# Turning the value tiles on TensorE instead of through DRAM in a two-layer transformer kernel

## The diff under test

A projected value tile is copied from PSUM to SBUF by ScalarE, turned by four transposes on TensorE back into the same bank, and split from there. The DRAM tensor, its store and loads, the VectorE transpose and the waits that guarded the borrowed buffers go. TensorE's transposes stand behind the query projection of units 0 and 4; the two halves of the split stand at the end of the same units. In the first layer the loads of `cen_in` and `w_in` get a semaphore of their own.

```diff
-                sp.dma_start(cen_in[:], cent).then_inc(ld_ffn, 16)
-                sp.dma_start(w_in[:], ffn_w.rearrange("(c p) i -> p c i", p=P)).then_inc(ld_ffn, 16)
+                sp.dma_start(cen_in[:], cent).then_inc(ld_cw, 16)
+                sp.dma_start(w_in[:], ffn_w.rearrange("(c p) i -> p c i", p=P)).then_inc(ld_cw, 16)
...
-                pe.wait_ge(ld_ffn, 64)
+                pe.wait_ge(ld_cw, 32)
...
-                tv = sb(at, "tv", [P, S], F32)
+                vT = sb(at, "vT", [P, S], F32)
...
                         def load_next(g):
                             sp.wait_ge(wk_split, g + 1)
-
-                            reached(sp, vt_ready, PAIR * g)
...
                         def load_out(g):
                             reached(sp, wo_split, GQ * g)
-
-                            sp.sem_inc(waits_seen, 1)
-                            sp.wait_ge(vt_ready, PAIR * g + 1)
...
-                        def store_values(g, b):
-                            sp.wait_ge(v_turned, PAIR * g + (b + 1))
-                            sp.dma_start(value_d[b].rearrange("a i b k -> (a i) (b k)"), tv[:]).then_inc(v_bounced, 16)
-
-                        def load_values(g, b):
-
-                            if b == 0:
-                                reached(sp, wo_split, GQ * g)
-                            else:
-                                sp.wait_ge(wk_split, g + (1 if at_group(g, NG - 1) else 2))
-                            sp.sem_inc(waits_seen, 1)
-                            sp.wait_ge(v_bounced, 16 * (PAIR * g) + 16 * (b + 1))
-                            for b_ in range(NQD):
-                                sp.dma_start(vd[b][QD * b_:QD * (b_ + 1), :].rearrange("p (a k) -> p a k", a=NQD),
-                                             value_d[b, :, :, b_, :].rearrange("a i k -> i a k")).then_inc(v_landed, 16)
...
-                                if u in (0, 4):
-                                    store_values(g, u // 4)
...
-                                if at_group(g, 0) and u == 0:
-
-                                    sp.wait_ge(mid_stored, 16 * PAIR * TB)
-                                    sp.wait_ge(xh_2, 3)
-                                if u in (0, 4):
-                                    load_values(g, u // 4)
...
                         def k_project(g, b):
                             pe.wait_ge(wk_split, g + 1)
-                            reached(pe, v_turned, PAIR * g + b)
+                            reached(pe, vt_ready, PAIR * g + b)
...
+                        def turn_v(g, b):
+                            pe.wait_ge(v_copied, PAIR * g + (b + 1))
+                            for t in range(TB):
+                                last = nc.tensor.transpose(ps[:, BANK_K, t * P:(t + 1) * P], vT[:, t * P:(t + 1) * P], ident[:])
+                            last.then_inc(vt_full, 1)
...
                                 elif not last:
                                     q_project(g + 1, u - 6)
+                                if u in (0, 4):
+                                    turn_v(g, u // 4)
...
+                        def v_copy(g, b):
+                            act.wait_ge(v_full, PAIR * g + (b + 1))
+                            nc.scalar.activation(vT[:], ps[:, BANK_K, :], ACT.Copy).then_inc(v_copied, 1)
...
                         def v_high(g, b):
-                            act.wait_ge(v_landed, 16 * NQD * (PAIR * g) + 16 * NQD * (b + 1))
-                            reached(act, o_full, UNITS * g + GQ * (b - 1))
-                            by_quadrant = lambda v: v.rearrange("p t (a d) -> p t a d", a=NQD)
-                            nc.scalar.activation(v_last[:, b, :].rearrange("p (a d) -> p a d", a=NQD), by_tile(vd[b])[:, TB - 1],
-                                                 ACT.Copy)
-                            nc.scalar.activation(by_quadrant(V[0][:, b]), by_tile(vd[b])[:, 0:TB - 1], ACT.Copy).then_inc(vt_hi, 1)
+                            act.wait_ge(vt_full, PAIR * g + (b + 1))
+                            nc.scalar.activation(v_last[:, b, :], ps[:, BANK_K, (TB - 1) * P:], ACT.Copy)
+                            nc.scalar.activation(V[0][:, b].rearrange("p t d -> p (t d)"), ps[:, BANK_K, 0:(TB - 1) * P],
+                                                 ACT.Copy).then_inc(vt_hi, 1)
...
+                                if u == 0 and not first:
+                                    v_copy(g, 0)
                                 if u == 2:
                                     k_high(g, 1)
+                                if u == 4:
+                                    v_copy(g, 1)
...
                                 elif not last:
                                     q_high(g + 1, u - 6)
+                                if u in (0, 4):
+                                    v_high(g, u // 4)
...
                                     p_high(g, u - 1)
-                                if u in (1, 5):
-                                    v_high(g, u // 4)
...
-                        def turn_values(g, b):
-
-                            dve.wait_ge(v_full, PAIR * g + (b + 1))
-                            dve.sem_inc(waits_seen, 1)
-                            reached(dve, v_bounced, 16 * (PAIR * g) + 16 * b)
-                            nc.vector.transpose(out=tv[:].rearrange("p (b t d) -> p t b d", b=NQD, t=TB),
-                                                in_=ps[:, BANK_K, :].rearrange("p (t b j) -> p t b j", t=TB, b=NQD)) \
-                                .then_inc(v_turned, 1)
...
                             for u in range(UNITS):
-                                if u in (0, 4):
-                                    turn_values(g, u // 4)
                                 maxima(g, u)
-                                if u in (2, 6):
-                                    v_low(g, u // 4)
...
                                 elif not last:
                                     q_low(g + 1, u - 6)
+                                if u in (0, 4):
+                                    v_low(g, u // 4)
```

More of the change, by code:

```diff
@@ L321, in adaln_two_blocks @@
             NSLOT = 3
-            ld_c, ld_w, ld_b, ld_ffn = (sem(n) for n in ("ld_c", "ld_w", "ld_b", "ld_ffn"))
+            ld_c, ld_w, ld_b, ld_cw, ld_ffn = (sem(n) for n in ("ld_c", "ld_w", "ld_b", "ld_cw", "ld_ffn"))
             ld_wm = [sem(f"ld_wm{k}") for k in range(len(MODS) // 2)]
@@ L613, in first_scalar @@
                 modulated1(1)
-                act.wait_ge(ld_ffn, 64)
+                act.wait_ge(ld_ffn, 32)
                 nc.scalar.activation(bias_hi[:], bias_r[0:ROW_LO + 1, :], ACT.Copy).then_inc(bias_step, 1)
@@ L905, in first_vector @@
                 link(nc.vector.tensor_copy(clidf[:], clid[:]))
-                dve.wait_ge(ld_ffn, 64)
+                dve.wait_ge(ld_ffn, 32)
                 link(nc.vector.tensor_scalar(onehot, asg[:], clidf[:, 0:1], None, ALU.is_equal))
@@ L1341, in adaln_two_blocks @@
                 k_full, k_hi, k_ready = (sem(n) for n in ("k_full", "k_hi", "k_ready"))
-                v_full, v_turned, v_bounced, v_landed = (sem(n) for n in ("v_full", "v_turned", "v_bounced", "v_landed"))
-                vt_hi, vt_ready = (sem(n) for n in ("vt_hi", "vt_ready"))
+                v_full, v_copied = sem("v_full"), sem("v_copied")
+                vt_full, vt_hi, vt_ready = (sem(n) for n in ("vt_full", "vt_hi", "vt_ready"))
                 s_full, max_done, exp_done, rinv_done, scaled = (sem(n) for n in (
@@ L1356, in adaln_two_blocks @@
                 stored = sem("stored")
-                value_d = nc.dram_tensor("turned_values", [PAIR, NQD, QD, NQD, P], F32, kind="Internal").ap()
-                vd = [wo_in[:, 0, :], wk_in[:].rearrange("p c d -> p (c d)")]
                 def reached(eng, s, count):
@@ L2060, in q_high @@
                             nc.scalar.activation(qT[0][:, u % 2, :], ps[:, BANK_Q, P:], ACT.Copy, scale=QSCALE).then_inc(q_hi, 1)
-                        by_tile = lambda v: v.rearrange("p (a t d) -> p t a d", a=NQD, t=TB)
+                        def v_copy(g, b):
+                            act.wait_ge(v_full, PAIR * g + (b + 1))
+                            nc.scalar.activation(vT[:], ps[:, BANK_K, :], ACT.Copy).then_inc(v_copied, 1)
                         def v_high(g, b):
-                            act.wait_ge(v_landed, 16 * NQD * (PAIR * g) + 16 * NQD * (b + 1))
-                            reached(act, o_full, UNITS * g + GQ * (b - 1))
-                            by_quadrant = lambda v: v.rearrange("p t (a d) -> p t a d", a=NQD)
-                            nc.scalar.activation(v_last[:, b, :].rearrange("p (a d) -> p a d", a=NQD), by_tile(vd[b])[:, TB - 1],
-                                                 ACT.Copy)
-                            nc.scalar.activation(by_quadrant(V[0][:, b]), by_tile(vd[b])[:, 0:TB - 1], ACT.Copy).then_inc(vt_hi, 1)
+                            act.wait_ge(vt_full, PAIR * g + (b + 1))
```

(16 more changed lines are left out.)

## What the kernel has to compute

```python
# B=4 sequences of S=512, D=512; 32 query heads, 8 key/value heads of 128
q = (hidden_states @ w_q).reshape(B, S, Hkv, g, D)
k = (hidden_states @ w_k).reshape(B, S, Hkv, D)
v = (hidden_states @ w_v).reshape(B, S, Hkv, D)
scores = jnp.einsum('bqhgd,bkhd->bhgqk', q, k) * scale
scores = jnp.where(causal, scores, -jnp.inf)
probs = jax.nn.softmax(scores.astype(jnp.float32), axis=-1)
attn = jnp.einsum('bhgqk,bkhd->bqhgd', probs, v)
return attn.reshape(B, S, Hq * D) @ w_o
```

## The kernel as it stood

| | before |
|---|---|
| runs, us | 1919.16, 1907.65, 1918.75 (median 1918.75) |
| the profiled execution: time / span, us | 1919.16 / 1917.2 |
| TensorE matmul busy, share of span | 1840.1 us, 96% |
| VectorE busy | 1265.4 us, 66% |
| ScalarE busy | 1108.3 us, 58% |
| GpSimd busy | 473.6 us, 25% |
| DMA, mean over the span | 152 GB/s, 292.09 MB |
| value tiles stored through DRAM | 32 stores of `tv` |

### Its profile

The page is one execution under the profiler, slowest core; times in us unless marked ns, Lnnn a source line. Parts: engine busy times, 40 slices in busy tenths (PEclk is TensorE's granted clock), DMA queues, the critical chain, the costliest instruction groups (busy, mean ns, idle before and its releaser), DMA issues. The chain is left out here.

```text
span 1917.2 us, 30131 instructions
## 1 busy us (share of the span) xinstructions
PE 1840.1 (96%) x9099; PEld 1532.2 (80%) x9099; DVE 1265.4 (66%) x3000; ACT 1108.3 (58%) x2581; POOL 473.6 (25%) x472
## 2 busy tenths in 40 slices
PE   6888889999999999999999999999999989999999
PEld 4456668888888888888888888888888867888887
DVE  5588867667677767666666766677676676544534
ACT  5564656667566656666666666666566654433423
POOL 3123242323424131232423123131312131010010
PEclk8898999999999999999999999999999999999999
DMA  9101365565655656576755646556564575111010
GB/s 355 70 1 66 121 193 174 183 211 158 207 175 180 191 157 184 147 226 202 220 173 160 191 141 187 164 163 186 155 186 145 155 236 166 61 50 66 5 60 22
DMA packets 193420, 292.09 MB, mean 152 GB/s; under 512 B 21304, under 2 KB 130872, under 8 KB 193344
## 3 DMA queue, kind: packets, MB, share of 16 engines
q1 hardware_dynamic: 192816, 290.11, 49.6%
q10 hardware_dynamic: 528, 1.05, 0.2%
HBM read 182.04 MB, written 109.05 MB: 152 GB/s over the span
## 5 line engine op out<-in xcount | busy, mean ns | idle before, releaser
L1777 PE MATMUL ps<-hA,wq 128*128 128x512 f32 x1536 | 387.2, 401 | 4.2 <-DVE qT L2253 4.2
L1843 PE MATMUL ps<-wo,oT 128*128 128x512 f32 x1536 | 367.7, 390 | 3.6 <-issue 2.1
L2096 ACT ACTIVATE pt<-pd 128x1280 fp32r<-128x1280 f32 x128 | 163.2, 1275 | 348.6 <-PE ps L1825 308.8
L2278 DVE CUSTOM_DVE_ANT_0 ps<-ps,mask 128x512 f32<-128x512 f32 (+3 forms) x512 | 235.9, 523 | 192.0 <-PE ps L1810 191.8
L1843 PEld LDWEIGHTS ps<-wo,oT 128*128 128x128 f32 x1536 | 287.6, 188 | 65.2 <-issue 5.1
L1777 PEld LDWEIGHTS ps<-hA,wq 128*128 128x128 f32 x1536 | 279.8, 189 | 61.2 <-issue 4.7
L2077 ACT ACTIVATE probs<-ps,nmax 128x512 f32<-128x512 f32 (+3 forms) x512 | 262.7, 532 | 96.5 <-DVE nmax L2278 96.3
L1825 PE MATMUL ps<-pt,V 128*128 128x512 f32 (+2 forms) x1152 | 255.5, 351 | 19.8 <-DVE pt L2302 19.4
L2085 ACT ACTIVATE probs<-probs,rinv 128x512 f32<-128x512 f32 (+3 forms) x512 | 246.3, 552 | 40.6 <-DVE rinv L2284 40.6
L1825 PEld LDWEIGHTS ps<-pt,V 128*128 128x128 f32 x1152 | 198.2, 192 | 49.0 <-issue 23.5
L1810 PE MATMUL ps<-kT,qT 128*128 128x512 f32 (+2 forms) x1152 | 225.3, 340 | 0.0
(11 more groups left out here) (236 smaller groups left out, 2612.9 us busy)
## 6 DMA issues: line engine op xcount, KB each, us to landing
turned_blocks<-tp SPq DMA_DIRECT2D x128, 640.0 KB, 3.0
pd<-turned_blocks SPq DMA_DIRECT2D x512, 160.0 KB, 3.3
wq_next<-in_L_attn_w_q_dram SPq DMA_DIRECT2D x16, 1024.0 KB, 7.0
wo_in<-in_L_attn_w_o_dram SPq DMA_DIRECT2D x16, 1024.0 KB, 7.2
wm<-in_L_wmod_dram SPq DMA_DIRECT2D x6, 2048.0 KB, 13.4
turned_values<-tv SPq DMA_DIRECT2D x32, 256.0 KB, 3.6
X<-in_L_attn_x_dram SPq DMA_DIRECT2D x4, 1024.0 KB, 11.1
wk_in<-in_L_attn_w_k_dram SPq DMA_DIRECT2D x16, 256.0 KB, 3.2
```

What stands on the lines that cost most here:

```text
L1777: last = nc.tensor.matmul(ps[:, bank, :], w[i][:, c, cols], hT[k][:, c, b * S:(b + 1) * S], start=(c == 0 and n == 0), stop=(c == DC - 1 a ...
L1843: last = nc.tensor.matmul(ps[:, bank, :], oT[x_][:, b, h, r * P:(r + 1) * P], wo[y_][:, h, :], start=(h == 0 and n == 0), stop=(h == GQ - ...
L2096: nc.scalar.activation(flat(pt[0][:]), flat(pd[:, u % 2]), ACT.Copy).then_inc(phi_done, 1)
L2278: nc.vector.tensor_tensor_reduce(out=v, in0=v, in1=mask[:, TB * P - KEYS[i]:], scale=-1.0, scalar=3e38, op0=ALU.add, op1=ALU.min, accum_ou ...
```

## Timing with the edit

Slower: a run takes 0.62% more time than it did.

| | before | after |
|---|---|---|
| median (runs), us | 1916.97 (8) | 1926.65 (8) |
| lowest to highest, us | 1907.65 to 1919.93 | 1924.19 to 1935.11 |
| ratio, 95% interval | | 1.0062 (1.004 to 1.0084) |
| the profiled execution: time / span, us | 1919.16 / 1917.2 | 1918.31 / 1916.4 |

The change makes the kernel 9.7 us slower, about 0.6%. The profiled execution of the kernel after is the quickest that it has shown, 8 us under its median, and is no longer than the profiled one of before. So the two traces can't be subtracted as wholes; they have to be compared stretch by stretch, and the median is the result.

The account below looks back on a forecast made before the run. The prediction took TensorE to bound the kernel in the second layer's attention. It added 13.8 us for transposes and gave back 4 us: 1918.75 + 13.8 - 4 = 1928.5 us, predicted as 1928 us, range 1914 to 1936 us.

Parts of the forecast that it names:

- TensorE bounds: Second layer's attention: TensorE busy all the time at clock 1.00, VectorE about 70%, ScalarE 65%; work added to its queue adds time.
- The price of the transposes: TensorE, 32 value tiles of four 128x128 fp32 transposes: 0.43 us each, read off the `xr` transposes, 13.8 us added.
- No new wait: ScalarE's value copy runs during TensorE's scores and 3 us query projection; the bank is free a unit before the next key projection.
- The return in the first group: Between 200 and 260 us, 9.5 us of TensorE's waits for `pt`, with late transfers: 4 us given back.
- In steady state this buys nothing: Removing one VectorE transpose and a trip through DRAM per tile gains no time in steady state.
- The split of the semaphore for the cluster weights: Worth half a microsecond at most; left out of the sum.
- The strongest way to the other side: First group's late transfers due to the value trip altogether: all 19.4 us of waits vanish, kernel takes 1913 us.

## Looking back

### Why the prediction was right, and where its terms were off

TensorE bounds: right, and it is the main cause. The kernel became slower because the four 128x128 transposes of each of 32 value tiles were added to an engine that has next to no gap in the attention of the second layer (1199.28 us busy of 1200 from 300 to 1500 us, after the change). With those transposes alone left out of the changed kernel it took 1909.63 us against 1926.65 with them; with four such transposes added to the kernel before, and nothing else, it took 1929.05 us against 1916.36 on the same chip.

The price of the transposes, forecast at 0.43 us a tile and 13.8 us: somewhat low. A group of 8 units without waits takes 83.63 us with no transposes and 84.58 us with its two tiles turned, in two pairs of kernels alike, so 0.48 us a tile and 15.4 us in all. The forecast had been read off another four transposes in the same kernel, as the step to the next block and the growth of that block. The step was right (0.35 us); the block behind, here the output projection, grew by 0.11 us, and by 0.07 us in the place read, where it is the scores.

The Trainium skill's page "VectorE: DVE Perf Modes", section "The three transpose paths", lists 390 ns for a 128x128 bf16 transpose on TensorE and 311 ns for VectorE's, which turns only blocks of 32x32. The fp32 transposes here took 272 ns each in the trace and cost the queue 0.12 us each, as they overlap one another and the matmuls around them; no run here shows the bf16 figures themselves. As an estimate from that page 128 transposes in sequence would be 50 us, three times what the runs show. Its section "Rules for kernel authors" would turn a 128x128 tile on TensorE where the result may go to PSUM; in this kernel, with TensorE full, that was the slower way, by the measured 9.7 us.

No new wait: right. The copy on ScalarE was done 3.8 us ahead of the transposes in the tile looked at, and no wait for it stands among TensorE's waits in the changed kernel.

The return in the first group, forecast at 4 us: right in kind, and small. With the price of the transposes taken off, the start of the attention (from the first key projection to the value projection at the end of the first group) is 5.4 us shorter without the trip than with it, as a mean over one trace of each of two kernels of either kind, which differ among themselves by 0.7 and 2.8 us. The prediction had counted waits that go; only 2.4 us are that. The other 3.0 us are the same matmuls at a higher granted clock: the mean clock of this stretch is 0.92 and 0.93 with the trip and 0.96 in both without it. At one place in the first group TensorE waited 5.15 and 4.86 us for `pt`, the turned probabilities, with the trip, and its next six matmuls took 2.58 us; without the trip it waited 0.64 and 1.85 us, and they took 1.46 us. Putting back only the trip's store and loads, into a DRAM buffer that nobody reads, brought 3.4 of the 5.4 us back in its trace. By the medians that kernel is 4.7 us slower (1931.34 against 1926.65 us), but its runs overlap with those of the changed kernel. So transfers and SyncE's queue are the larger part as far as these traces go; what the remaining 2 us are, VectorE's transpose ahead of the maxima or the waits on borrowed buffers, was not taken apart.

"In steady state this buys nothing": missed by a little. Without the trip the other groups together are 3.0 us shorter. In the kernel before against the changed one without transposes it is 3.4 us: 1.6 us in the group in which the pair of sequences changes (85.27 against 83.63 us), where TensorE waited 1.39 us for `pt`, and 1.8 us from 291 to 673 us, in the groups in which the later sequences are also prepared, 0.46 us of it a wait for `oT`. In the other pair, with the transposes in both kernels and their price taken off, the group of the change of pair gave nothing (84.5 against 84.6 us) and the earlier groups 2.8 us. TensorE is not quite without waits there; why some of its blocks are longer there without a wait was not taken apart.

Summed: 15.4 - 5.4 - 3.0 = +7.0 us by the traces, against +9.7 us by the medians (7.7 to 16.1 us by the interval of the ratio). The 2.7 us between the two are not explained; the stretch behind the last group's value projection alone differs by up to 4.9 us from trace to trace. The predicted sum, 13.8 - 4 = +9.8 us, lands on the median with the one term 1.6 us too small and the other 4.4 us too small; that it is this close is luck, that it is on this side and of this size is not. The split of the semaphore for the cluster weights, left out of the sum, gave nothing that lasts: TensorE's wait of 0.49 us for the load went, waits of 0.92 and 0.25 us for ScalarE right behind it came, and at 40 us the two traces stand as far apart (0.26 us) as they did at 28 us (0.27 us).

The strongest way to the other side was that every wait for `pt` was due to the trip. It was not: 14.5 of 19.4 us are still there without it.

### What to carry to other kernels

When an engine is full in the trace, price each instruction added to it by the step in its timeline from block to block, with the growth of the block behind, and multiply. Moving work to it from engines with room loses unless it takes away more than that; here it took away 8.4 us against 15.4 us, although the old way looked clumsy (a store, four loads and a 32x32 transpose). To find what a trip that is off the path still costs, look first at the stretches where the full engine waits, count there both the waits and the clock behind them, and put the traffic back alone. And when the profiled execution isn't near the median, compare stretches between fixed points of the timeline, not spans.

### What the runs showed of the hardware

TensorE's granted clock after a wait differed from place to place, and between executions of the same place. In the kernel before, TensorE waited 5.15 us and then ran at 0.50 of full speed, which is 1.2 GHz; six matmuls took 2.58 us. After a wait of 1.70 us they took 1.47 us, at 1.00, which is 2.4 GHz. Waits and matmuls of the timeline, first before, then after:

```profile
254.90 2.58 PE L1825 MATMUL ps<-pt,V 128*128 128x512 f32 x6 [5.15 <-DVE pt L2302]
...
268.53 1.47 PE L1825 MATMUL ps<-pt,V 128*128 128x512 f32 x6 [1.70 <-DVE pt L2302]
...
1550.77 2.50 PE L1825 MATMUL ps<-pt,V 128*128 128x512 f32 x6 [3.08 <-DVE pt L2302]
```

```profile
248.40 1.46 PE L1798 MATMUL ps<-pt,V 128*128 128x512 f32 x6 [0.64 <-DVE pt L2271]
...
1554.67 1.46 PE L1798 MATMUL ps<-pt,V 128*128 128x512 f32 x6 [2.95 <-DVE pt L2271]
```

The first rows of the two are the same place of the program as well.

The granted clock in the stretches behind these waits (columns as above), before and then after:

```profile
255.00:258.00 3.00, 3.00 (x10) 0.50 0.14 57
268.00:272.00 4.00, 3.47 (x20) 1.00 1.11 256
...
1551.00:1554.00 3.00, 3.00 (x11) 0.50 0.32 127
```

```profile
1554.00:1557.00 3.00, 2.33 (x16) 1.00 0.19 44
```

The last row of either is the same wait at the same place of the program, 3.08 and 2.95 us long: behind it one execution lost a microsecond over six matmuls and the other lost nothing. So one microsecond of the spread between executions stands at this one place. Over whole runs of the kernel after, the time goes with the mean granted clock: its profiled execution had 0.991 and 1918.31 us, the slowest of its other runs 0.980 and 1935.11 us, and the rest 0.984 to 0.986 and 1924.19 to 1928.35 us. What sets the clock behind a wait in one execution and not in another, no run here shows.
